# Spectral layer, last stage: half of the transposes between residual and inverse row transform, column transform last, silu over bank pairs; the first stage's loop written out

### Which function is being tuned?

```python
g = _gn(x)                                  # 32 groups of 2 channels
res = einsum('nhwi,io->nhwo', g, res_w) + res_b
x_ft = rfft2(g);  out0 = blk0 (first 32 rows of modes) x W0;  out1 = blk1 (last 32) x W1
y = irfft2(out_ft)                          # zero outside the two blocks
out = x + silu(y + res)
```

### What does the change do?

In the first stage the loops of SyncE, ScalarE, VectorE and TensorE over images 1 to 7 become Python loops, so their instructions are written out seven times and every semaphore value and address is a constant. A wait on `ones_set` and an empty instruction ahead of `along_w` go. In the last stage:

- TensorE's order becomes R, the first half of T, W, the second half of T, H.
- The four banks of R are numbered 0, 1, 2, 3 in the order in which they are filled, so that two banks next to each other are finished together, and silu is two instructions of 128 x 1024 in place of four of 128 x 512. R's waits on silu are then met two banks at a time.
- ScalarE copies H after silu and not ahead of it.
- The round of banks 4 to 7 is renumbered: H is the fifth fill of the unit. H now waits for the first addition of its own unit (`added_part` of `3 * (unit - 1) + 1`), since it takes the bank of T's first fill.

The core of the diff (the three other `Fori` loops are replaced in the same way as the one shown):

```diff
-                chunks = sp.snap(CHUNKS * n + PER_MACRO * (macro + 1))
-                sp.wait_ge(stats_done, chunks)
-                sp.wait_ge(fw_done, chunks)
+                sp.wait_ge(stats_done, CHUNKS * n + PER_MACRO * (macro + 1))
+                sp.wait_ge(fw_done, CHUNKS * n + PER_MACRO * (macro + 1))
...
-            with sp.Fori(0, N - 1) as n:
+            for n in range(N - 1):
...
-                for i, r in enumerate(PAIRS):
-                    act.wait_ge(z_done, BAND * unit + i + 1)
-                    nc.scalar.activation(tail_cell[u % 2][:, :, r, :], psum[:, r, :].rearrange("p (m q) -> p m q", q=32),
-                                         ACT.Silu).then_inc(silu_done, 1)
+                for i in range(2):
+                    act.wait_ge(z_done, BAND * unit + 2 * i + 2)
+                    nc.scalar.activation(tail_cell[u % 2][:, :, i:i + 3:2, :].rearrange("p m r q -> p r m q"),
+                                         psum[:, 2 * i:2 * i + 2, :].rearrange("p r (m q) -> p r m q", q=32),
+                                         ACT.Silu).then_inc(silu_done, 2)
...
-                    if ahead:
-                        copy_rows_back(n + 1, u, 1 - cur, 4 + 5 * u % 4)
-                    silu(n, u, None if first else cur)
+                    silu(n, u, None if first else cur)
+                    if ahead:
+                        copy_rows_back(n + 1, u, 1 - cur, 4 + (5 * u + 4) % 4)
...
-                            pe.wait_ge(silu_done, BAND * (unit - 1) + i + 1)
+                            pe.wait_ge(silu_done, BAND * (unit - 1) + 2 * (i // 2) + 2)
...
                     residual(n, u, cur, free=not (first and u == 0))
-                    if ahead:
-                        if u == 0:
-                            pe.wait_ge(modes_ready, n + 2)
-                        if not (first and u < 2):
-                            pe.wait_ge(added_part, 3 * (unit - 2) + 1)
-                        along_h_back(u, 4 + 5 * u % 4, modes[1 - cur])
+                    back = (n if u else n - 1, u - 1 if u else ROUNDS - 1)
+                    fill = 5 * u if ahead else 0
+                    if not (first and u == 0):
+                        pe.wait_ge(silu_done, BAND * unit)
+                        if not (first and u < 2):
+                            pe.wait_ge(added_part, 3 * (unit - 2) + (3 if ahead else 2))
+                        if u == 0:
+                            pe.wait_ge(added, unit - 1)
+                        turn_back(*back, 0, (4 + fill % 4, 4 + (fill + 1) % 4))
                     if u == 0:
                         pe.wait_ge(ih_copied, ROUNDS * (n + 1))
                     along_w_back(n, u, cur)
...
+                        if ahead:
+                            pe.wait_ge(ih_copied, ROUNDS * (n + 1) + u)
+                        turn_back(*back, 1, (4 + (fill + 2) % 4, 4 + (fill + 3) % 4))
+                    if ahead:
+                        if u == 0:
+                            pe.wait_ge(modes_ready, n + 2)
+                        if not (first and u == 0):
+                            pe.wait_ge(added_part, 3 * (unit - 1) + 1)
+                        along_h_back(u, 4 + (5 * u + 4) % 4, modes[1 - cur])
```

More of the change, by code:

```diff
@@ L385, in _ @@
             copy_rows_h(0)
-            with act.Fori(0, N - 1) as n:
+            for n in range(N - 1):
                 for k in range(CHUNKS):
@@ L517, in _ @@
                 measure(0, macro, cells[:, macro])
-            with dve.Fori(0, N - 1) as n:
+            for n in range(N - 1):
                 sum_means(n)
@@ L589, in image @@
                         for b in range(TAIL):
-                            bank = 4 + (b if last else (5 * u + 1 + b) % 4)
+                            bank = 4 + (b if last else (5 * u + b) % 4)
                             add_x(n if u else n - 1, u - 1 if u else ROUNDS - 1, b, bank)
@@ L614, in along_w @@
             def along_w(n, two, turned_out=False):
-                pe.wait_ge(ones_set, 1)
                 if turned_out:
@@ L623, in along_w @@
                     pe.wait_ge(x1_loaded[k % XSLOTS], 32 * (2 * n + k // XSLOTS + 1))
-                pe.nop(nofuse=True)
                 for j in range(QUAD):
@@ L664, in _ @@
             turn(0)
-            with pe.Fori(0, N - 1) as n:
+            for n in range(N - 1):
                 for two in range(CHUNKS // 2):
@@ L717, in residual @@
                         if a == 0 and free:
-                            pe.wait_ge(silu_done, BAND * (unit - 1) + i + 1)
+                            pe.wait_ge(silu_done, BAND * (unit - 1) + 2 * (i // 2) + 2)
                         for g in range(2):
-                            ins = nc.tensor.matmul(psum[C * g:C * (g + 1), r, :], w_cur[32 * r:32 * (r + 1), cur, a, :],
+                            ins = nc.tensor.matmul(psum[C * g:C * (g + 1), i, :], w_cur[32 * r:32 * (r + 1), cur, a, :],
                                                    xt_cell[u % 2][32 * r:32 * (r + 1), :, g, :, a, :],
@@ L731, in along_w_back @@
                             h = (r % 2) * (R // BAND) + BAND * u + 2 * sub
-                            ins = nc.tensor.matmul(psum[:, r, 256 * sub:256 * (sub + 1)], rows_back[cur][half, h:h + 2, :],
+                            ins = nc.tensor.matmul(psum[:, PAIRS.index(r), 256 * sub:256 * (sub + 1)], rows_back[cur][half, h:h + 2, :],
                                                    ew[half, :], start=False, stop=True, skip_group_check=True)
```

### Where does the old version spend its time?

How to read it: one execution, slowest core, us unless ns; L and a number is a source line. 1 busy time by engine, 2 the same in 40 slices (tenths; PEclk the granted TensorE clock), 3 DMA queues, 4 the chain that set the end, 5 groups by cost and what they waited for, 6 DMA issues and landing times.

```text
span 1553.2 us, 52975 instructions
## 1 busy us (share of the span) xinstructions
PE 1356.0 (87%) x23090; PEld 900.0 (58%) x23090; DVE 1057.9 (68%) x2219; ACT 545.4 (35%) x985; POOL 54.1 (3%) x58
## 2 busy tenths in 40 slices
PE   4889899999988544553799999999999999999997
PEld 1445545545547444443566666666666666666665
DVE  5788877987975432221177777777777777777896
ACT  1324424424424000000344444444444444444433
POOL 0000000000000000001200100101001010000000
PEclk9999999999999655555999999999999999999998
DMA  9999989988997999999589999999999999999997
GB/s 319 324 295 293 310 270 298 296 287 284 293 282 180 323 310 310 311 311 272 163 282 337 354 347 328 381 336 356 351 335 370 335 352 361 338 340 340 350 402 284
DMA packets 415326, 489.80 MB, mean 315 GB/s; under 512 B 11594, under 2 KB 281930, under 8 KB 415178
## 3 DMA queue, kind: packets, MB, share of 16 engines
q1 hardware_dynamic: 404010, 470.75, 93.1%
q0 software_dynamic: 2464, 8.40, 2.4%
q10 hardware_dynamic: 8704, 8.39, 1.6%
HBM read 344.89 MB, written 142.61 MB: 314 GB/s over the span
## 4 chain that ended last, share of the span: by engine, by line
PE 63%; SPq 11%; DMA 10%; DVE 8%; ACT 5%; issue 3%; POOL 0%; ACTq 0%; DVEq 0%; POOLq 0%
PE psum L720 19%; PE psum L732 16%; PE psum L707 8%; PE psum L743 8%; SPq L256 8%; PE psum L629 6%; DMA ring<-x 6%; DVE cells L466 5%; DMA ring<-w 3%; ACT work L368 3%; PE psum L654 3%; SPq L222 3%; PE psum L694 2%; ACT spectrum L379 1%; DVE early L466 1%
## 5 line engine op out<-in xcount | busy, mean ns | idle before, releaser
L576 DVE TENSOR_TENSOR ring<-psum,ring 128x512 f32<-128x512 f32 x512 | 318.0, 684 | 186.7 <-PE psum L743 186.7
L570 DVE STREAM_TRANSPOSE work<-ring 128x2048 f32<-128x2048 f32 x128 | 294.7, 2302 | 54.0 <-PE psum L720 38.9
L466 DVE BATCH_NORM_STATS2 cells<-ring 128x6 f32<-128x256 f32 x800 | 263.6, 412 | 72.3 <-DMA ring<-x 72.0
L720 PE MATMUL psum<-work,w_cur 32*64 32x512 f32 x4096 | 302.9, 600 | 2.5 <-issue 1.7
L421 ACT ACTIVATE work<-psum 128x512 f32<-128x512 f32 x512 | 264.4, 603 | 105.9 <-PE psum L732 105.9
L629 PE MATMUL psum<-ring,const 64*64 64x512 f32 x2048 | 250.9, 630 | 42.0 <-ACT work L362 22.3
L732 PE MATMUL psum<-const,spectrum 64*128 64x256 f32 x2048 | 255.7, 389 | 0.0
L732 PEld LDWEIGHTS psum<-const,spectrum 64*128 64x128 f32 x2048 | 187.3, 186 | 52.2 <-issue 35.2
L427 ACT COPY spectrum<-psum 128x512 f32<-128x512 f32 x128 | 74.9, 585 | 377.6 <-PE psum L707 377.6
L694 PE MATMUL psum<-ring,work 128*32 128x64 f32 x4096 | 114.0, 294 | 106.3 <-DMA ring<-w 89.1
L629 PEld LDWEIGHTS psum<-ring,const 64*64 64x64 f32 x2048 | 81.2, 140 | 171.2 <-issue 170.9
(11 more groups left out here) (55 smaller groups left out, 488.4 us busy)
## 6 DMA issues: line engine op xcount, KB each, us to landing
ring<-x SPq DMA_DIRECT2D x256, 512.0 KB, 8.3
ring<-x SPq DMA_DIRECT2D x128, 1024.0 KB, 9.4
out<-ring SPq DMA_DIRECT2D x128, 1024.0 KB, 6.2
ring<-w SPq DMA_DIRECT2D x128, 512.0 KB, 7.4
mixed_modes<-work ACTq DMA_DIRECT2D x32, 256.0 KB
work<-mixed_modes POOLq DMA_DIRECT2D x16, 512.0 KB, 11.0
const<-table SPq DMA_DIRECT2D x1, 848.0 KB, 4.7
spare<-table SPq DMA_DIRECT2D x4, 0.0 KB
```

What stands on the lines that cost most here:

```text
L466: ins = nc.vector.bn_stats(target[:, g, :], rows[:, :, :, 2 * g:2 * g + 2])
L570: nc.vector.transpose(xt[u % 2], x_flat[u % USLOTS]).then_inc(xt_ready, 1)
L576: ins = nc.vector.tensor_tensor(row, psum[:, bank, :], row, ALU.add)
L720: ins = nc.tensor.matmul(psum[C * g:C * (g + 1), r, :], w_cur[32 * r:32 * (r + 1), cur, a, :], xt_cell[u % 2][32 * r:32 * (r + 1), :, g, : ...
```

### How fast was the old version?

| | us |
|---|---|
| median of 3 runs | 1551.4 (1547.66 to 1554.14) |
| profiled execution, its own time | 1554.99 |
| its span | 1553.2 |
| TensorE busy | 1356.0 (87%) |
| VectorE busy | 1057.9 (68%) |
| ScalarE busy | 545.4 (35%) |
| GpSimd busy | 54.1 (3%) |
| data moved | 489.80 MB, mean 315 GB/s |

### What was expected?

The order of TensorE's own work was taken to bound the last stage, no transfer. Terms -35.5 + 6.9 - 3.5 = -32.1 from the profiled 1555.0 give 1522.9; the median lies 3.6 below, so 1519 us, range 1505 to 1549.

### What happened to the run time?

The kernel now needs 2.4% less time.

The changed kernel takes 1513.07 us (median of 4 runs, 1509.93 to 1518.77) against 1551.46: a ratio of 0.976, with a 95% interval of 0.9732 to 0.9787. Run again later beside other kernels it gave 1509.37 and 0.9736 (0.9709 to 0.9763). The forecast was 1519. The profiled execution has a span of 1508.2 us, 45.0 less than the one before.

What follows compares the result with a forecast made beforehand.

Steps and rivals of the forecast that it cites:

- The bound, and R without its wait: Last stage: TensorE's own work order bounds; R's late row group waits for silu, costing 0.19 to 0.39 us; R 2.28 to 1.93.
- Silu in time: Images 0 to 6: wide silu 1.00 us, pair seen ended at 3.23 behind W's start, new R at 3.44, 0.2 spare.
- The cut of T: Last stage: splitting T adds 0.03 us a unit, between nothing and 0.20; three tiling-mode switches a unit before and after.
- New waits: Last stage: H's wait for its own unit's first addition is covered by 1.4 us; ScalarE's copy and the transfers fit too.
- The last image: Without H to cover silu, R's third bank waits: 5.64 us from W to W against 5.21, 16 x 0.43 = +6.9 us.
- The first stage: Dropping register-computing instructions saves 0.5 us an image, 7 x 0.5 = -3.5 us, between nothing and 1 us an image.
- The prediction's own sign that it would be wrong: Among the signs listed as showing the prediction wrong: a first stage that moves by more than 7 us either way.

### Why was the prediction right, and where not?

- **The bound, and R without its wait.** Right. R is 1.90 for the 1.93 of the forecast; the wait alone was worth 0.38 us a unit, at the upper end (0.39) of the two bounds and not the pause's 0.19. The row with an unhindered R at the start of the stage was the one to trust.
- **Silu in time.** Right: pair 1.94 us for 1.89, a wide silu 1.022 for 1.00, time to spare 0.2.
- **The cut of T.** The 0.03 us did not come. With the 0.03 of R it is why a unit is 5.83 and not 5.90, and why the units gave 40.5 and not 35.5. What T's first half loses behind R (0.15), W gains. At R-T, T-H and H-R the next weight loads begin only 0.07 us before the work ahead of them ends, and inside T and W they begin earlier: 0.22 (983.60 for 983.82) and 0.37 (985.23 for 985.60). So the trace has three drained switches a unit, as the prediction counted. This agrees with the rule of the Trainium skill (TensorEngine Tiling (Array Packing), Key Properties) that a change of the tiling mode drains TensorE.
- **New waits.** Right, and the cover is real: with it gone H waits, and the change gives 0.5% in place of 2.4%.
- **The last image.** 5.65 for 5.64. It has 15 R's that wait, not 16, because the first R of the image still follows an H: its period is 4.87 and shorter than before. From the first R to the last the image lost 6.1 us. From the last R to the end it gained 1.4 (16.5 to 15.1), which the sum left out: the last T waits for two additions of the unit before and no longer for four. 4.7 lost for 6.9.
- **The first stage.** 4.9 us timed (2.0 to 7.6) for 3.5, within its bounds of 0 to 7; by the stretches 0.7 us an image for 0.5. But it was 13.4 in the profiled execution. What the sum had no term for is the lower clock, whose stretches come in more or fewer of the images. The prediction's own sign that it would be wrong, a first stage that moves by more than 7 us, came true there.
- **The start of the last stage** took 3.5 us more, which no step foresaw. 1.3 of them belong to the change: ScalarE's table load ahead of the first silu now waits for W as the silu does (the order list ahead of the prediction has it, `ACT_TABLE_LOAD [waits z_done]`), and stands in the chain at 756.00 with 0.83 + 0.46 us, once in the program; with the narrow silu in the new order it began at 750.5 and is not in the chain. The rest is no effect that can be given to the change, for this stretch took 49.2 us in one trace of the changed kernel and 42.4 in the other, and 41 to 50 over all kernels of the study, in no order that follows an edit. In the chain the pieces that come and go are "issue", TensorE waiting for nothing the profile shows: one of 3.3 to 4.7 us in every trace (4.42 at 732.05 after, 4.15 at 744.99 before) and others of up to 3.5. What sets them stays open.

### What carries over to other kernels?

An engine that is busy all the time can still hide a wait: look for pauses in its weight loads that name another engine, and compare a piece with the one place in the trace where nothing held it back. Put between a buffer's last write and its next use as much other work of the same engine as its reader takes, and check the places where that work is missing, here the last image, which wanted the old order. Two profiled executions are not enough to size a term of a few microseconds; count the same stretch in several images and several runs.

### What was not expected?

A loop's registers cost 0.02 to 0.2 us at each place on the chain, 0.7 us an image of 57 over four engines; this is small beside the clock, which took 1.7 us in the images in which it fell. Straight code lost little: 109 units took 637.9 us for 109 x 5.83 = 635.5. This agrees with what the Trainium skill (Runtime: NRT & Kernel Launch, Instruction fetch mechanics) says of sequential fetch, that it is mostly hidden. Writing loops out also changed ScalarE's table loads, from 16 to 3 in the program.
